# Walk stage of a graph network kernel: TensorE's update products, bases and turns placed slot by slot

### What is the reference?

```python
# first layer, per node (D = 256)
h = relu(concatenate([x, aggregated], -1) @ W_upd + b_upd)       # products
mu, var = mean(h), mean(square(h - mu))
x = x + (h - mu) * rsqrt(var + 1e-5) * gamma + beta              # x + beta is the "base"
h = maximum(layernorm(x), 0)                                     # input of the second layer, turned
# second layer, per node, over the edges that end in it (96 attributes)
out1 = segment_sum(edge_attr, dst)
out2 = segment_max(edge_attr, dst)
```

### What was edited?

TensorE's instructions of this stage are the same ones, and only their order differs. Products of fifth `c` come in slots -4 to 0 of the fifth, one block a slot; bases in slots 8, 9, 11, 12 and 13; turns in slots 21 (two), 22 (one) and 23 (two). Where fifths overlap in a slot, the older fifth's work comes first. The waits on semaphores are unchanged. The two matmuls of `shift()` now come behind the last turns.

```diff
-                    for c in range(len(parts) + 1):
-                        if c < len(parts):
-                            for b in parts[c]:
-                                multiply(b)
-                            for b in parts[c][0:2]:
-                                base(b)
-                        if c == 0:
+                    def update_work(c, d):
+                        b0 = parts[c].start
+                        if d == 21:
+                            turn(b0)
+                            turn(b0 + 1)
+                        if d == 22:
+                            turn(b0 + 2)
+                        if d == 23:
+                            turn(b0 + 3)
+                            turn(b0 + 4)
+                        if 8 <= d < 10:
+                            base(b0 + d - 8)
+                        if 11 <= d < 14:
+                            base(b0 + d - 9)
+                        if -4 <= d < PART - 4:
+                            multiply(b0 + d + 4)
+                    for s in range(-4, UPD_PERIOD * (len(parts) - 1) + UPD_SLOTS):
+                        for c in range(len(parts)):
+                            if -4 <= s - UPD_PERIOD * c < UPD_SLOTS - 2:
+                                update_work(c, s - UPD_PERIOD * c)
+                        if s == 6:
                             spread_heads()
-                        if c == len(parts):
-                            shift()
-                        if c > 0:
-                            for b in parts[c - 1]:
-                                turn(b)
-                        if c < len(parts):
-                            for b in parts[c][2:PART]:
-                                base(b)
+                    shift()
```

### What does the profiler show before the change?

The page is one execution under the profiler, slowest core; times in us unless marked ns, Lnnn a source line. Parts: engine busy times, 40 slices in busy tenths (PEclk is TensorE's granted clock), DMA queues, the critical chain, the costliest instruction groups (busy, mean ns, idle before and its releaser), DMA issues. The chain is left out here.

```text
span 2457.9 us, 20304 instructions
## 1 busy us (share of the span) xinstructions
PE 1134.3 (46%) x5278; PEld 805.4 (33%) x5278; DVE 1449.4 (59%) x3645; ACT 455.6 (19%) x952; POOL 1414.0 (58%) x1447
## 2 busy tenths in 40 slices
PE   7788888887576279999900000000024111111105
PEld 5577777675243145655600000000023000000004
DVE  6699998887878532232146677776664334434432
ACT  3122222221011111112200000000014333333332
POOL 3677777774235210000167777777743777777774
PEclk9899999999666579999955555555557555555557
DMA  6777877775656410000046666666634666666664
GB/s 181 233 248 239 253 238 245 237 240 179 233 181 216 154 39 10 10 9 9 18 151 210 211 210 206 205 206 208 210 118 132 209 213 208 208 213 211 207 208 143
DMA packets 200168, 433.85 MB, mean 177 GB/s; under 512 B 40757, under 2 KB 116422, under 8 KB 200052
## 3 DMA queue, kind: packets, MB, share of 16 engines
q1 hardware_dynamic: 130888, 249.67, 28.5%
q0 software_dynamic: 67936, 182.02, 27.4%
q10 hardware_dynamic: 1228, 0.87, 0.1%
HBM read 262.80 MB, written 169.57 MB: 176 GB/s over the span
## 5 line engine op out<-in xcount | busy, mean ns | idle before, releaser
L393 POOL DMA_INDIRECT msg_rows<-message_source_table,source x416 | 399.0, 959 | 169.6 <-issue 122.2
L1818 POOL DMA_INDIRECT att_rows<-att_table,lane_source x416 | 419.3, 1008 | 126.7 <-issue 126.7
L1839 POOL DMA_INDIRECT att_rows<-message_source_table,lane_source x416 | 393.5, 946 | 156.6 <-issue 126.4
L1922 PE MATMUL late_ps<-ident,att_largest 128*4 128x128 f32 x1 | 0.4, 376 | 549.9 <-DVE att_largest L2048 549.9
L516 PE MATMUL msg_ps_sum<-msg_by_edge,msg_rows 128*128 128x128 f32 x1664 | 210.1, 279 | 58.0 <-DVE aggT L649 58.0
L1970 PE MATMUL late_ps<-w_selfT,hT 128*125 128x256 f32 x100 | 49.8, 649 | 400.1 <-DVE x L2207 400.1
L516 PEld LDWEIGHTS msg_ps_sum<-msg_by_edge,msg_rows 128*128 128x128 f32 x1664 | 194.0, 192 | 95.5 <-issue 95.2
L1394 POOL DMA_INDIRECT att_terms<-aggT,first_edge x25 | 29.5, 1180 | 323.8 <-ACT aggT L1518 323.8
L504 PE MATMUL msg_ps_window<-msg_window,msg_by_node 128*128 128x256 f32 x832 | 207.5, 393 | 12.0 <-DMA msg_window<-message_window_table 12.0
L2200 DVE SCALAR_TENSOR_TENSOR att_rows<-att_rows,lane_line,late_ps_share 128x256 f32<-128x256 f32 x208 | 99.9, 480 | 167.1 <-ACT late_ps_share L1902 158.0
L2070 DVE SCALAR_TENSOR_TENSOR aggT<-aggT,lane_carry,att_rows 128x260 f32<-128x260 f32 x388 | 190.3, 490 | 13.6
(11 more groups left out here) (326 smaller groups left out, 2361.9 us busy)
## 6 DMA issues: line engine op xcount, KB each, us to landing
att_states<-aggT SPq DMA_DIRECT2D x104, 528.0 KB
msg_window<-message_window_table SPq DMA_DIRECT2D x416, 128.0 KB
best_states<-att_rows SPq DMA_DIRECT2D x104, 512.0 KB
attr_states<-aggT SPq DMA_DIRECT2D x32, 768.0 KB
attr_states<-attr_work SPq DMA_DIRECT2D x20, 768.0 KB
attr_work<-in_edge_attr SPq DMA_DIRECT2D x23, 384.0 KB
msg_rows<-message_source_table,source POOLq DMA_INDIRECT x416
att_rows<-att_table,lane_source POOLq DMA_INDIRECT x416
```

Of the source, the lines that this page charges most:

```text
L393: nc.gpsimd.indirect_dma_start(rows[:, s, t, :], None, self.source_table, bass.IndirectOffsetOnAxis(ap=self.source[:, at:at + 1], axis=0)) ...
L1818: nc.gpsimd.indirect_dma_start(rows[:, t % ring, :], None, self.attention_table, bass.IndirectOffsetOnAxis(ap=self.lane_source[:, t:t + 1] ...
L1839: nc.gpsimd.indirect_dma_start(best_rows[:, g % SLOTS, t, :], None, self.source_table, bass.IndirectOffsetOnAxis(ap=self.lane_source[:, g ...
```

### How fast was the old version?

| what | value |
|---|---|
| median of 3 runs (2450.95 to 2461.61) | 2459.43 us |
| the profiled execution's own time | 2459.7 us |
| its span in the profile | 2457.9 us |
| VectorE busy in the span | 1449.4 us (59%) |
| TensorE busy in the span, matmul | 1134.3 us (46%) |
| VectorE in the stretch 600 to 840 us, which holds this stage | 196.23 us of 240 |
| TensorE in the same stretch | 143.90 us of 240 |
| mean of one turn's matmul (two per block), L991 | 434 ns |
| starts of the eight walk operations of one slot and of the operation behind them | 691.45 to 693.27 us |
| DMA share and rate, 700 to 720 us | 0.85, 279 GB/s |

### Faster or slower?

The edit hardly moved the run time (-0.32%).

| | before | changed |
|---|---|---|
| median of 15 runs each | 2457.59 us | 2448.92 us (2445.62 to 2452.59) |
| ratio, 95% interval | | 0.9968 (0.9961 to 0.9975) |
| span of the first profiled execution | 2457.9 us | 2447.9 us |
| stage in that profile | 238.1 us | 233.2 us |
| stage in further profiles | 241.7 us | 228.8 and 233.4 us |

A forecast was written before the change was run, and what follows sets the result against it. VectorE's walk was taken to bound the stage: about 29 us of waits for product 0 become about 24 us for bases (some 21 in three fifths, about 2 first, 1 last), giving 2454 us, range 2436 to 2467 us.

The forecast's parts named there:

- within 0.5%: Whole kernel: time stays within 0.5% of the kernel before, chance 0.59; faster by more 0.29, slower by more 0.12.
- the old wait would go: VectorE's slot 13: the 7.08 us wait for product 0 behind the last base goes in four fifths, about 29 us.
- Its start: Start of the stage: the rest of the 31.9 us of waits for first rectified products, said to stay.
- a new wait of 5 to 7 us would come at base 2, and 1 us at bases 3 and 4: VectorE waits for bases behind turns, bases 0, 1 and products 0, 1; three fifths pay whole, some 21 us.
- the first and the last fifth: New waits for bases: about 2 us in the first fifth, which has no turns ahead, about 1 us in the last.
- transfers have no less rest than before: Transfers in the stage: no less rest than before the change; no time was booked for them.
- the shift behind the last turns: End of the last turns: the shift ends about when VectorE wants it, costing at most 1 us.
- The danger named: Clock stays 0.50: base 2 comes 10 us late, bases 3 and 4 some 4 us each; kernel about 2485 us.
- the kernel without any such wait: Whole kernel: were all waits gone, it would end at 2430 us.

### Why was the prediction right, point by point?

The forecast was 2454 us with a range of 2436 to 2467 us, and "within 0.5%" as the likeliest case; 2448.92 us and a ratio of 0.9968 were measured. Its mechanism holds, and the gain was under-sized: 5 us were forecast and 8 us came. There are two profiles of the kernel before and three of the changed one. A "burst" is TensorE's work from a fifth's first turn to the end of the next fifth's base 2.

**The main cause.** The change swaps one wait of VectorE for another. The wait for the first rectified product of a fifth, 31.9 us in the kernel before, is down to 0.3 us; a new wait for bases, 23.2 us, has come up; in the mean of the profiles the two kinds together fell by 9.7 us (32.7 to 23.0 us) and the waits on DMA grew by 1.4 us (5.7 to 7.1 us), which leaves the 8 us of the kernel. Both waits are one fault in two places. TensorE works its queue in order, and in it something VectorE wants at slot 13 stands behind something that cannot start earlier: in the kernel before, product 0 behind the last base; in the changed one, base 2 behind the turns, two bases and two products.

**That the old wait would go** in the four later fifths (about 29 us) was right. Its start, which was said to stay, went too in the first profile: 2.3 us to 0.3 us. But in a second profile of the changed kernel it was 2.6 us, and 0.3 us again in a third (2.3 and 2.0 us before), so the change alone does not decide it.

**That a new wait of 5 to 7 us would come at base 2, and 1 us at bases 3 and 4**, was right: 7.53, 7.44 and 5.32 us, and 0.4 to 0.8 us each. Base 2 was forecast 15 to 17 us behind the norm, with VectorE coming for it after some 10; in the fifth looked at it ended 16.8 us behind the first turn, and VectorE came after 9.4 us. The size is partly luck: the forecast had no term for when the clock rises, and over the nine bursts of three profiles it rose 8.5 to 14.7 us behind the first turn, with base 2 late by 4.6 to 7.5 us. That the queue is the reason is shown: with bases 0 and 1 alone put ahead of the turns the waits for bases were 5.8 us and the kernel took 2435.1 us; with all products put ahead of the turns instead, no wait for bases was left and it took 2426.0 us.

**What was mis-sized:** the first and the last fifth, forecast at 2 and 1 us, waited 0 us for bases. In the first fifth no turns stand ahead of the products, and base 2 was ready at 636.2 us, with the clock at 1.00, while VectorE took it at 642.2 us. In the first pair of profiles the new waits were 23.2 us and not 24, and with the start's 2 us the stage lost 8.4 us of these waits and not 5. Against it stand 3.3 us more of waits on DMA in that pair (4.7 to 8.0 us). In the mean of the profiles, the 8.3 us of waits saved are the 5 us forecast, 1.5 us because the old wait was 30.5 us in the four later fifths and not 29, 2.1 us because the new one was 21.9 us and not 24, and 1.1 us at the start, less 1.4 us on DMA. The forecast held that transfers have no less rest than before and booked nothing for them; the 1.4 us lie within their scatter (4.7 and 6.7 us before; 8.0, 4.5 and 8.8 us after). For the shift behind the last turns it allowed 1 us, and no wait for it shows.

**The danger named,** that products spread between waits might keep the clock at 0.50 and make the kernel slower, did not come true for the change. It was a real one all the same. With bases 0 and 1 and products 0 and 1 all put ahead of the turns, TensorE was busy for 53.65 of 54 us at 0.50, and the kernel took 2442.6 us, 7.5 us more than with only the two bases moved. And the clock sets most of the wait's size: in a kernel with 32 more matmuls in TensorE's idle time ahead of the turns, a burst that came 0.16 us behind them ran at 1.00, took 10.1 us and had base 2 late by 0.85 us; the same burst of the same trace at 0.50, 4.28 us behind them, took 16.5 us and was 7.19 us late. That kernel took 2433.7 us. The Trainium skill, page "TensorE: Matmul & The Clock Gate", Part 1, says that "the default state is throttled, and activity releases the throttle"; the bursts that follow an idle stretch of 9 us or more (up to 19.8 us) agree, all starting at 0.50. The 54 busy us at 0.50 do not: there the measurement decides, and what held the clock down stays open. That it was down is sure, for a product and a base took 7.1 us there and 3.8 us at 1.00.

**That slots are the right grid** was neither claimed nor needed. With the old loop kept, fifth by fifth, and only products 0 and 1 of the next fifth moved ahead of the turns, the kernel took 2434.6 us, a ratio of 0.9895 to the kernel before, against 0.9968 with the slots.

**Where the rest of the possible gain went.** The forecast put the kernel without any such wait at 2430 us. With all products in TensorE's idle stretch ahead of the turns it took 2426.0 us, a stage of 208.1 us, in which VectorE waited 4.9 us for DMA and 2.4 us for the first products, beside the 5.2 us for the lanes' first rows that all these kernels have at its end. So the change, at a ratio of 0.9968, took about a quarter of what that order takes at 0.9874.

### What carries over to other kernels?

When one engine's work is spread over a table of slots, ask of each item not only when its result is wanted, but what it stands behind in its own queue, and whether that can start by then: an item that must wait for another engine blocks everything behind it, and work that could run in the idle time ahead of it belongs there. A wait that ends on TensorE's burst of work is also sized by the clock in that burst: here 0.85 us late at 1.00 and 7.19 us at 0.50. Read the next wait on the path before you book the removal of the present one.

### What did the runs show of the hardware that had not been expected?

- The granted clock does not follow from a busy TensorE alone. In the changed kernel's bursts it rose 8.5 to 14.7 us after the first turn (nine bursts in three profiles), though TensorE worked without a gap. With bases 0 and 1 moved away it rose 3.5 to 4.5 us after it (three bursts in one profile). In the order with two products and two bases moved it stayed at 0.50 while TensorE was busy 53.65 of 54 us, and in a second execution while it was busy 24.00 of 24 us and 47.65 of 48 us.
- Matmuls added ahead of the bursts (24 or 32, 0.44 us each at clock 1.00) paid only where they reached the burst: with a gap of 3.6 us between the last one and the first turn the clock fell 1 us into the burst, with 4.28 us it fell 0.4 us into it, and with 0.16 and 1.13 us it stayed at 1.00. The kernel with 24 is at a ratio of 0.9974 and the one with 32 at 0.9908, some 16 us apart.
- The same instructions took a stage of 228.8 to 233.4 us over three executions of the changed kernel, and of 238.1 and 241.7 us over two of the kernel before. The rest of the kernel took 2210.2 to 2219.8 us over 14 profiles.
